# Row attention of the second layer: planned steps, strided projections, 32-column ones tiles and a mask added by matmul

## The edit

The order of the steps is now laid out by a small simulated plan (`RowPlan`) with a cost for each step. The projections fill two banks at once and write PSUM four elements apart, so that the copies out of it read in sequence. The maxima of a 128-row block are one step over two banks. The causal mask is added by a bf16 matmul with the identity, to the first product and to the scores. The denominators are summed by matmuls with 32-column tiles of ones into a bank of their own; ScalarE copies them and the outputs out, VectorE takes the reciprocal once for a sequence, and a matmul with a constant (`pick2`) spreads it over the heads' rows (`inverse`). The outputs have one bank. The weight split on GpSimd runs at once when the weights are there. The two `keep_warm` calls of the phase are gone. Not shown: the costs of the other steps in the plan, and most removed lines, which stand in the functions above.

```diff
+ROW_KINDS = "qkv"
 ROW_TILES = [(c, x) for c in range(CH) for x in (1, 0) if x or c < CB]
-ROW_MAXIMA = [(c, x) for c in range(CH - 1, -1, -1) for x in (0, 1) if c >= CB or not x]
...
+ROW_RING, ROW_SCORES = 2, 2
+ROW_WORK_STEPS = ("project", "max", "top", "inverse", "out")
+ROW_QUEUE = 2
...
+class RowPlan:
+    def __init__(self):
+        self.steps, self.now = [], 0.0
+        self.vector = self.scalar = 0.0
+        self.ring, self.used = [0.0] * ROW_RING, 0
+        self.tiles, self.scored = [0.0] * ROW_SCORES, 0
+        self.ready = {}
+    def slot(self):
+        return self.ring[self.used % ROW_RING]
+    def read(self, ends):
+        self.ring[self.used % ROW_RING] = ends
+        self.used += 1
+    def put(self, step, cost):
+        self.steps.append(step)
+        self.now += cost
+        return self.now + 0.2
...
+    def weigh(self, n, c):
+        at = self.put(("weigh", n, c), 0.3 + 0.00125 * (S - P * c))
+        if c == CH - 1:
+            done = self.on_vector(self.on_scalar(at, 1.0), 1.76)
+            self.ready["rows", n] = done
+            self.ready["o", n] = self.scalar
...
+    plan = RowPlan()
+    first = [("project", 0, i) for i in range(3)]
+    work = []
     for n in range(NP):
-        done, total = 0, sum(4 * (S - P * c) for c in range(CH))
...
+        work += [("max", n, c) for c in range(CH)] + [("top", n)]
+        if n < OC - 1:
+            work += [("project", n + 1, i) for i in range(3)]
+    scores = [(n, i) for n in range(NP) for i in range(len(ROW_TILES))]
+    weighs, late = [], []
+    for step in first:
+        plan.project(*step[1:])
+    while work or scores or weighs or late:
+        choices = []
+        if weighs:
+            n, c = weighs[0]
+            at = max(plan.ready["exp", n, c], plan.ready["v", n // 2], 0.0 if c else plan.ready.get(("o", n - 1), 0.0))
+            choices.append((at, 0 if len(weighs) > ROW_QUEUE else 3, "weigh"))
...
+        able = [x for x in choices if x[0] <= plan.now]
+        at, _, kind = min(able, key=lambda x: x[1]) if able else min(choices)
+        plan.now = max(plan.now, at)
...
-    ps = [ph.sb(f"ps{i}", [P, S]) for i in range(2)]
...
+    pr = [ph.sb(f"p{c}", [P, S - P * c]) for c in range(CH)]
+    ones = ph.sb("ones", [P, 32])
     mz = ph.sb("mz", [P, 2, CH, P], F32R)
-    ri = ph.sb("ri", [P, BANK])
     on = [ph.sb(f"on{n}", [P, BANK]) for n in range(NP)]
+    dn = ph.sb("dn", [P, S // 4])
+    rd = ph.sb("rd", [P, S // 4])
     vd = [nc.dram_tensor(f"{tag}_values{i}", [P * H, HS], F32).ap() for i in range(OC)]
-    banks = Banks(ph, [K.bank(i) for i in range(ROW_WORK)])
-    tiles = [K.bank(ROW_WORK + i) for i in range(ROW_SCORES)]
-    o_ps = [K.bank(ROW_WORK + ROW_SCORES + i) for i in range(2)]
+    banks = Banks(ph, [K.psum[:, 2 * i:2 * i + 2, :].rearrange("p b k -> p (b k)") for i in range(ROW_RING)])
+    tiles = [K.bank(2 * ROW_RING + i) for i in range(ROW_SCORES)]
+    o_ps, d_ps = K.bank(6), K.bank(7)
...
-    def heads(x, rows, h, odd):
-        return x[rows, :].rearrange("p (t i) -> p i t", i=H)[:, 8 * h + odd:8 * h + 8:2, :]
+    def heads(x, rows, odd):
+        return x[rows, :].rearrange("p (t h e o) -> p h t e o", h=2, e=4, o=2)[:, :, :, :, odd]
+    def projected(w, odd):
+        return w[HS * odd:HS * odd + HS, :].rearrange("p (h t e) -> p h t e", h=2, e=4)
...
-                if kind == "project" and i == 1:
...
+                if kind == "project" and ROW_KINDS[i] == "q":
+                    sp.wait_ge(s_rnd, 4 * n + 2)
+                    for half in range(2):
+                        a = slice(S * half, S * half + S)
+                        sp.dma_start(qa[n][HS:P, a].bitcast(F32), qa[n][0:HS, a].bitcast(F32)).then_inc(s_qd[2 * n + half], 16)
+                if kind == "project" and ROW_KINDS[i] == "k":
+                    sp.wait_ge(s_rnd, 4 * n + 4)
                     sp.dma_start(kb[n][0:HS, :].bitcast(F32), ka[n][0:HS, :].bitcast(F32)).then_inc(s_kb, 16)
-                if kind == "project" and i == 5:
-                    for h in range(2):
-                        banks.read(sp, work["project", n, 4 + h])
+                if kind == "project" and ROW_KINDS[i] == "v":
+                    banks.read(sp, work[kind, n, i])
...
-            zero, e = pool.to_reg(0.0), 0
...
+            pool.wait_ge(K.s_ex1, loaded)
+            for e in range(ex.n):
+                pool.tensor_copy(ex.w1h[:, e, :], ex.w1[:, e, :]).then_inc(s_wh, 1)
+                pool.wait_ge(s_wh, e + 1)
+                pool.tensor_tensor(ex.w1l[:, e, :], ex.w1[:, e, :], ex.w1h[:, e, :].bitcast(F32), ALU.subtract)
...
-                    what, h = ROW_PROJECTIONS[i]
                     w = banks.filled(act, work[s])
-                    if what == "v":
+                    if ROW_KINDS[i] == "v":
                         if n:
                             act.wait_ge(s_vd, 16 * n)
-                        act.activation(vs[:, BANK * h:BANK * h + BANK], w, ACT.Copy)\
-                           .then_inc(banks.free[work[s][0]], 1)
+                        act.activation(vs[:], w, ACT.Copy).then_inc(banks.free[work[s][0]], 1)
                     else:
+                        hi = (qa, ka)[i][n]
                         for odd in range(2):
-                            act.activation(heads((ka if what == "k" else qa)[n], slice(0, HS), h, odd),
-                                           w[HS * odd:HS * odd + HS, :].rearrange("p (i t) -> p i t", i=4),
-                                           ACT.Copy).then_inc(s_rnd, 1)
+                            act.activation(heads(hi, slice(0, HS), odd), projected(w, odd), ACT.Copy).then_inc(s_rnd, 1)
                 if kind == "top":
-                    w, a = banks.filled(act, work[s]), S * (n % 2) + BANK * i
-                    act.activation(qb[n // 2][HS:HS + 1, a:a + BANK], w[HS:HS + 1, :], ACT.Copy)\
+                    w, a = banks.filled(act, work[s]), S * (n % 2)
+                    act.activation(qb[n // 2][HS:HS + 1, a:a + S], w[HS:HS + 1, :], ACT.Copy)\
                        .then_inc(banks.free[work[s][0]], 1)
                 if kind == "score":
                     c, x = ROW_TILES[i]
                     at = TILES * n + i
                     act.wait_ge(s_st, at + 1)
-                    if c and n:
+                    if n:
                         act.wait_ge(s_pv, CH * (n - 1) + c + 1)
-                        act.wait_ge(s_add, (CH - 1) * (n - 1) + c)
...
+                    act.activation(pr[c][:, a - P * c:b - P * c], tiles[at % ROW_SCORES][:, 0:b - a], ACT.Exp,
+                                   scale=scale).then_inc(s_p, 1)
+                if kind == "weigh" and i == CH - 1:
+                    act.wait_ge(s_pv, CH * (n + 1))
+                    if n:
+                        act.wait_ge(s_rd, n)
+                        act.wait_ge(s_on, n)
+                    act.activation(dn[:], d_ps[:, 0:S // 4], ACT.Copy).then_inc(s_os, 1)
+                    act.activation(on[n][:], o_ps, ACT.Copy).then_inc(s_os, 1)
...
-                if kind == "project" and ROW_PROJECTIONS[i][0] != "v":
-                    what, h = ROW_PROJECTIONS[i]
+                if kind == "project" and ROW_KINDS[i] != "v":
                     w = banks.filled(dve, work[s])
-                    hi, lo, rows = (ka, ka, slice(HS, P)) if what == "k" else (qa, qb, slice(0, HS))
+                    hi, lo, rows = ((qa, qb, slice(0, HS)), (ka, ka, slice(HS, P)))[i]
                     for odd in range(2):
-                        dve.wait_ge(s_rnd, 8 * n + 2 * i + odd + 1)
...
+                        dve.wait_ge(s_rnd, 4 * n + 2 * i + odd + 1)
+                        last = dve.tensor_tensor(heads(lo[n], rows, odd), projected(w, odd),
+                                                 heads(hi[n], slice(0, HS), odd).bitcast(F32), ALU.subtract)
                     last.then_inc(banks.free[work[s][0]], 1)
                 if kind == "max":
-                    c, x = ROW_MAXIMA[i]
                     if n >= 2 and i == 0:
-                        for y in range(2):
...
+                        banks.filled(dve, work["top", n - 2, 0])
                     w = banks.filled(dve, work[s])
+                    dve.reduce_max(mz[:, n % 2, i, HS:HS + 1], w[:, 0:P * (i + 1)], AX.X, negate=True)\
+                       .then_inc(banks.free[work[s][0]], 1)
+                if kind == "weigh" and i == CH - 1:
+                    dve.wait_ge(s_os, 2 * n + 1)
                     if n:
-                        dve.wait_ge(s_on, n)
...
+                        banks.filled(dve, work["inverse", n - 1, 0])
+                    dve.reciprocal(rd[:], dn[:]).then_inc(s_rd, 1)
+                if kind == "inverse":
+                    w = banks.filled(dve, work[s])
+                    dve.wait_ge(s_os, 2 * n + 2)
+                    dve.tensor_tensor(on[n][:], on[n][:], w[:, 0:BANK], ALU.mult).then_inc(s_on, 1)
+                    dve.wait_ge(s_on, n + 1)
```

(167 more changed lines are left out.)

97 lines of the change are left out of this document (7 added, 90 removed).

## What the kernel has to compute

```python
q = jnp.einsum('bxy,iyk->bxik', x, Wq).reshape(h, b, t, hs)
k = jnp.einsum('bxy,iyk->bxik', x, Wk).reshape(h, b, t, hs)
v = jnp.einsum('bxy,iyk->bxik', x, Wv).reshape(h, b, t, hs)
wei = jnp.einsum('hbqd,hbkd->hbqk', q, k) * hs ** (-0.5)
causal = jnp.tril(jnp.ones((t, t), dtype=bool))
wei = jax.nn.softmax(jnp.where(causal, wei, -jnp.inf), axis=-1)
out = jnp.einsum('hbqk,hbkd->hbqd', wei, v).reshape(b, t, h * hs)
out = out @ proj_w.T + proj_b
```

## Where the time went without the edit

| what | value |
|---|---|
| time, median of 3 runs | 474.99 us (472.13 to 475.85) |
| span of the profiled execution, slowest core | 472.7 us |
| spans of the 8 cores | 459.6 to 472.7 us |
| mean granted TensorE clock, slowest core | 0.912 |
| TensorE matmul busy | 412.0 us (87%) |
| VectorE busy | 281.8 us (60%) |
| ScalarE busy | 244.7 us (52%) |
| GpSimd busy | 92.5 us (20%) |
| row attention within the span | about 320.9 to 427 us |

### Its profile

One profiled execution on the slowest core, in us unless ns is written; L12 is line 12 of the kernel. 1 busy time (PEld: TensorE's weight loads), 2 busy tenths in 40 slices (PEclk: granted clock), 3 DMA queues, 4 the chain that ended last, 5 costly groups with the idle time before them and its releaser, 6 DMA issues. The chain is left out here.

```text
span 472.7 us, 7398 instructions; the slowest of 8 cores (459.6 to 472.7 us)
## 1 busy us (share of the span) xinstructions
PE 412.0 (87%) x2493; PEld 255.2 (54%) x2493; DVE 281.8 (60%) x736; ACT 244.7 (52%) x473; POOL 92.5 (20%) x136
## 2 busy tenths in 40 slices
PE   5889999999999888867899995986898998997892
PEld 2445555555545644444566563953564554544892
DVE  2389986868437601438777701636678779673533
ACT  1516466766776552344466784548284243323453
POOL 5361001111114221200000001304001366510000
PEclk9899999999999998698899997788589599999798
DMA  6111120100000000001205200962525000000000
GB/s 164 21 24 44 28 61 24 26 6 5 7 7 3 10 6 1 0 1 28 49 23 148 77 5 4 299 197 44 134 44 134 1 1 1 1 1 1 1 1 11
DMA packets 25721, 19.45 MB, mean 41 GB/s; under 512 B 11380, under 2 KB 22452, under 8 KB 25300
## 3 DMA queue, kind: packets, MB, share of 16 engines
q1 hardware_dynamic: 25252, 17.81, 15.0%
q0 software_dynamic: 432, 1.18, 0.9%
HBM read 11.75 MB, written 1.18 MB: 27 GB/s over the span
## 5 line engine op out<-in xcount | busy, mean ns | idle before, releaser
L546 ACT ACTIVATE attn_pr<-psum 128x512 f32<-128x512 f32 (+1 forms) x216 | 112.6, 586 | 51.7 <-PE psum L677 51.3
L605 DVE TENSOR_REDUCE attn_mx<-psum 128x1 f32<-128x512 f32 x128 | 82.6, 685 | 18.4 <-PE psum L665 17.9
L665 PE MATMUL psum<-kpad,qp 128*128 128x512 f32 (+3 forms) x256 | 87.7, 397 | 6.0 <-DMA kpad<-attn_kc 2.4
L677 PE MATMUL psum<-qp,kpad 128*128 128x256 f32 (+3 forms) x320 | 80.8, 340 | 1.8 <-ACT attn_pr L546 1.3
L601 DVE CUSTOM_DVE_ANT_0 psum<-psum,maskq_sb 128x128 f32<-128x128 f32 (+3 forms) x128 | 59.2, 520 | 29.6 <-PE psum L665 29.3
L665 PEld LDWEIGHTS psum<-kpad,qp 128*128 128x128 f32 x256 | 44.3, 191 | 46.5 <-issue 28.7
L677 PEld LDWEIGHTS psum<-qp,kpad 128*128 128x128 f32 x320 | 53.7, 194 | 24.3 <-ACT attn_pr L546 14.2
L690 PE MATMUL psum<-attn_pr,v 128*32 128x256 f32 (+3 forms) x640 | 62.3, 462 | 0.4 <-POOL attn_pr L503 0.2
L503 POOL TENSOR_SCALAR_AFFINE_SELECT attn_pr<-attn_pr 128x512 f32<-128x512 f32 x32 | 20.4, 636 | 85.9 <-ACT attn_pr L546 85.9
L1282 ACT ACTIVATE attn_p<-psum 128x512 f32<-128x512 f32 (+3 forms) x40 | 17.9, 468 | 32.7 <-PE psum L1392 32.6
L510 POOL TENSOR_TENSOR attn_ct<-attn_oe,attn_inv 128x512 f32<-128x512 f32 (+1 forms) x7 | 7.9, 1122 | 124.1 <-ACT attn_inv L563 124.1
(11 more groups left out here) (184 smaller groups left out, 624.5 us busy)
## 6 DMA issues: line engine op xcount, KB each, us to landing
ex_w<-in_w SPq DMA_DIRECT2D x44, 128.0 KB, 3.2
kpad<-attn_kc SPq DMA_DIRECT2D x52, 64.0 KB, 2.0
pick<-in_pick POOLq DMA_DIRECT2D x1, 1024.0 KB
attn_qa<-attn_qa SPq DMA_DIRECT2D x2, 512.0 KB, 4.1
attn_kb<-attn_ka SPq DMA_DIRECT2D x2, 512.0 KB, 4.5
attn_values<-attn_vs SPq DMA_DIRECT2D x2, 512.0 KB, 3.8
ex_w<-attn_values SPq DMA_DIRECT2D x2, 512.0 KB
ex_w<-in_x SPq DMA_DIRECT2D x2, 256.0 KB, 4.4
```

The lines of the kernel that those rows point to most:

```text
L546: act.activation(pr[chunk_no[n, c] % RING][:, j:j + heads, a:a + w], tiles[at % TILES][:, 0:heads * w].rearrange("p (j q) -> p j q", q=w), ...
L605: last_read = dve.reduce_max(dst, w[:, 0:heads * keys].rearrange("p (j k) -> p j k", j=heads), AX.X, negate=True)
L665: last = pe.matmul(w[:, keys * h:keys * h + keys], qp[:, job.g, q:q + P], kpad[:, job.g, j + h, BANK * x:BANK * x + keys], start=True, sto ...
L677: last = pe.matmul(tiles[at % TILES][:, job.at(c, h)], kpad[:, job.g, j + h, P * c:P * c + P], qp[:, job.g, job.q0 + a:job.q0 + job.qw], s ...
```

## Expected

It took row attention to be bound by ScalarE and VectorE at its start, then by TensorE and VectorE together; 14 us added TensorE work less 4, 1, 1.5 and 12 gave -4.5, so 470.5 us, range 461 to 483.

## Timing with the edit

Change in run time: +6.3%.

| | before | after |
|---|---|---|
| time, median of 4 runs | 474.68 us (472.13 to 475.85) | 509.29 us (503.06 to 522.25) |
| ratio after / before | | 1.063, 95% interval 1.056 to 1.071 |
| span of the profiled execution, slowest core | 472.7 us | 505.1 us (all cores: 489.8 to 505.1) |
| row attention, from its table load to the next phase's, median of 8 cores | 106 us (103.9 to 108.9) | 132 us (130.8 to 136.1) |
| of that, TensorE with no matmul under way, median | 14.4 us | 16.6 us |

The half-clock time is a sum over 2 us windows of each core's phase: length times (1 - granted clock) times 2.

What follows compares the result with a forecast made beforehand.

Steps and rivals of the forecast that it cites:

- the rival: Whole kernel: TensorE already the limit, nothing in the middle comes back, 14 us against 6.5, 482 us; slower by over 1%: 0.33.
- TensorE is busy nearly all the time behind the start, so its work counts; VectorE binds beside it.: Second layer's row attention, behind its start: TensorE's work, partly at half clock, and VectorE's adding of eight probability chunks bind together.
- The ones cost half of the weighing, 12 us.: Row attention's denominators: 32-column ones matmuls run four side by side, costing half of the weighing's 24 us, 12 us.
- The 64 masks cost 5 us.: Row attention: 64 mask matmuls of 128 columns, at the same cost per column, add about 5 us to TensorE.
- The old denominators leave with 6.3 us, the new inverse puts 3.5 us back.: Row attention on TensorE: removing the old denominators saves 6.3 us, the new inverse adds 3.5 us.
- 12 us of waits and half-clock time come back.: Middle of row attention: with VectorE's additions and fused mask and GpSimd's select gone, 12 us are recovered.
- The first queries and keys are ready 4 us earlier, the maxima save 1 us.: Row attention's start: projection copies take 1024 elements in the time of 512, saving 4 us; shorter maxima save 1 us.
- The tail saves 1.5 us.: End of row attention: without its last additions, the tail gets 1.5 us shorter.

## Review

### Why the prediction was wrong

The kernel took 6.3% more (interval 5.6 to 7.1%), about 30 us, where 4.5 us less were forecast; even the rival, 482 us, stopped far short. **The main cause is work that was added to TensorE, which already set the pace of this phase.** With the mask matmuls left out and the ones matmuls (which sum the denominators) kept for one chunk of eight, the kernel fell by 19.8 us. The second part is more time at half clock: with TensorE's waits at the end of each sequence filled by dummy matmuls, the changed kernel fell by 10 us. Of these at most 6.5 us are the change's, as half-clock time rose from 15 to 28 us and half of a stretch at half clock is the most that it can cost. With both edits the kernel stood 0.5% above the kernel before.

- *TensorE is busy nearly all the time behind the start, so its work counts; VectorE binds beside it.* The first half is right: within a sequence TensorE is busy 5.00 us of 5.00 in the new kernel. VectorE bound little: all that TensorE waited for its sums in the old kernel was 2.9 us on core 0 and 4.4 us on core 1, and its 36 us less of busy time show in no gain.
- *The ones cost half of the weighing, 12 us.* This step failed first. It was read off 640 first-layer instructions of 462 ns in 62.3 us, "four side by side". Count times mean over busy time, here 4.7, isn't a measure of how fast they stream: the new kernel's slow ones matmuls give more, 256 of 428 ns in 22.3 us, which is 4.9. Four at once did hold for that layer (four of 512 columns in 1.06 us). It didn't carry over, because here the moving operand is read with a step of four fp32 elements: the four matmuls of 256 columns took 1.09 us, and 0.64 us when only the step was taken away. The group was 22.3 us busy, with sequential reads 14.9 us. Leaving out the ones of seven chunks of eight, 17.9 us busy, took 14.5 us off the time.
- *The 64 masks cost 5 us.* About right: without them the kernel took 5.3 us less, with intervals that touch, and its phase 3.0 us less.
- *The old denominators leave with 6.3 us, the new inverse puts 3.5 us back.* The inverse's matmuls were 4.4 us busy on core 0 and 5.4 us on core 4, part of that at half clock. With the measured sizes, 22.3 + 5.3 + 4.4 - 6.3, TensorE got some 26 us more work, not 14.
- *12 us of waits and half-clock time come back.* This step failed worst, and in sign. It took for granted that the chains of VectorE and GpSimd caused the waits and the half clock, and that all of it would go: on core 0 of the old kernel TensorE was idle for 5.0 us between the first and the last exponential and at half clock for 14 us, which could cost 7 us at most, so 12 us was everything that there was. Instead TensorE's idle time in the phase went from 14.4 to 16.6 us and its half-clock time from 15 to 28 us (medians of the cores). Between the first and the last exponential it was idle for 5.0 to 6.8 us before and 7.3 to 7.5 us after. What changed is where the waits lie. Inside a sequence they are gone, and they stand at its end: the sums are copied by ScalarE, inverted by VectorE (1.75 us) and spread by TensorE, the maxima's row is copied in one piece of 1.0 us, and too little stands beside them in the order. Behind these waits the clock fell to 0.50 for 3 to 14 us at a time. The length of one wait doesn't decide it: in the old kernel, core 1 waited 1.51 us with the clock at 1.00 behind it, and core 0 waited 0.94 us and had 14 us at half clock behind it. Of each core one line shows the matmul with the wait before it, and one a window of 5 us behind it, in which the first number behind the comma is TensorE's busy time and the third from the end the clock; core 1 comes first:

```profile
364.38 0.67 PE L1415 MATMUL psum<-attn_ps,attn_ones 128*64 128x256 f32 x4 [1.51 <-DVE attn_ps L1325]
365.00:370.00 5.00, 5.00 (x25) 2.82 (x23) 4.79 (x9) 1.64 (x4) 2.49 (x5) 1.00 0.00 0
...
364.69 0.64 PE L1376 MATMUL psum<-identr,attn_mz 128*128 128x128 f32 x4 [0.94 <-DVE attn_mz L1309]
365.00:370.00 5.00, 5.00 (x18) 2.67 (x18) 2.83 (x4) 1.78 (x3) 1.13 (x3) 0.57 0.09 19
```

- *The first queries and keys are ready 4 us earlier, the maxima save 1 us.* The copies halved as predicted (1081 ns for 1024 elements), and the first maximum started 8.3 us after the first projection instead of 11.2. That is 2.9 us. But the first score started 21.0 us after it instead of 19.3: a projection of the second pair, 3.7 us at half clock, was put in front of it, and the maxima's row was copied whole.
- *The tail saves 1.5 us.* Wrong way: from the last exponential to the phase's last copy it was 11.2 us instead of 8.8. The forecast had no term for the 19 dummy matmuls that the old kernel ran there at a clock of 1.00, and that were taken out. In the new kernel the tail's two matmul groups ran at half clock: the output projection took 3.70 us instead of 2.23. First the old tail on core 0, then the new one on core 4:

```profile
420.71 1.68 PE L130 MATMUL psum<-maskq_sb 128*128 128x512 bf16 x7
...
423.57 2.76 PE L130 MATMUL psum<-maskq_sb 128*128 128x512 bf16 x12
426.27 2.23 PE L1425 MATMUL psum<-pw,attn_on 128*64 128x128 f32 x32
```

```profile
452.61 0.38 ACT L1385 ACTIVATE attn_dn<-psum 128x256 f32<-128x256 f32 x1 [1.93 <-PE psum L1489]
453.03 1.75 DVE L1413 RECIPROCAL attn_rd<-attn_dn 128x256 f32<-128x256 f32 x1 [21.22 <-ACT attn_dn L1385]
454.93 2.04 PE L1497 MATMUL psum<-attn_rd,pick 128*128 128x256 f32 x4 [2.38 <-DVE attn_rd L1413]
...
457.84 3.70 PE L1504 MATMUL psum<-pw,attn_on 128*64 128x128 f32 x32 [0.87 <-DVE attn_on L1417]
461.58 0.29 DVE L1422 COPY acc<-psum 128x128 f32<-128x128 f32 x1 [3.88 <-PE psum L1504]
```

The forecast's rival had the mechanism (TensorE the limit, nothing comes back), but its 7.5 us were short by the ones' real cost and had no term for more half clock. The old order would not have saved it: with the same steps in the old fixed order the kernel took 14 us more. Whether another order would take the waits at a sequence's end away stays open. The sizes are less certain than the cause: sequential reads gave 4.6 us with intervals that overlap, and the parts needn't add, as each changes where the clock falls (with masks and most ones left out, half-clock time rose to 34 to 45 us).

### What to carry to other kernels

Where one engine is busy throughout, work moved to it from engines with slack comes onto the time: taking ones matmuls of 17.9 us busy time off TensorE gave 14.5 us. Freeing the others (VectorE lost 36 us of busy time here) gave nothing that shows. Read what packed narrow matmuls cost from one packed group's length in the timeline, with the same access step, not from count times mean over busy time. Ask of waits that are to come back how many there are, and what in the new order will wait instead: here TensorE's idle time hardly changed, its half-clock time nearly doubled, and dummy matmuls in the waits took 10 us off.

### What the runs showed of the hardware

- Four 32-column fp32 matmuls side by side, 256 columns each, took 0.64 us with the moving operand in sequence and 1.09 us with a step of 16 bytes. Two 64-column ones of 512 columns with a step of 8 bytes took 1.12 us in the kernels before and after, beside 1.06 us for four 32-column ones of 512 in sequence. The Trainium skill, "Advanced Engine Details and Errata", section SBUF Cachelines, says that lines are of 16 bytes and need at least two hits each to be read at full rate; a step of 16 bytes has one hit a line and one of 8 bytes two, and the trace agrees: 1.7 times the time with the first, about the sequential time with the second.
- The projections write PSUM four fp32 elements apart in the new kernel, and cost the same: 277 ns a matmul for the keys, as in sequence (281 ns). The Trainium skill, "Advanced Engine Details and Errata", section PSUM Cachelines, says that any pattern that isn't contiguous slows matmuls down significantly; for these fp32 matmuls of 128 columns the measurement differs, and decides.
- In the changed kernel the granted clock fell from 1.00 to 0.50 behind waits of 1.6 to 2.4 us in some sequences and not in others, and with the waits filled it stayed at 1.00. In the kernel before it fell on core 0 behind a wait of 0.94 us and stayed up on core 1 behind one of 1.51 us. The Trainium skill, "TensorE: Matmul & The Clock Gate", section What's actually happening, describes 1.2 GHz as the idle state and 2.4 GHz as the busy one, set by recent activity; the two levels in the trace agree.
- A bf16 mask matmul of 128 columns has a mean of 0.25 us in the profile but took 0.05 to 0.08 us of the kernel's time (5.3 us for 64 by the time, 3.0 us by the phase).
